# Attention scores and maxima on two 64-row halves of the array, with the mask and the subtraction of the maxima as matmuls

## The edit

- q and k stacks now have the four products twice: two row halves of 64 rows with the same content. A score tile uses one half, by its column c; the order of the four columns in a group is 0, 2, 1, 3, which puts the first and the second of a pair on different halves.
- Minus the maximum no longer stands in the stacks. A second matmul (a matrix of ones over two rows of maxima, 33 rows high) adds it to each score tile in the same bank.
- A side unit covers two banks, one from each half of the array, and one VectorE instruction takes the maxima of both. The mask of diagonal blocks is added by two narrow bf16 matmuls of 128 columns; the custom VectorE instruction goes.
- Side buffers are two of two banks (three of one before); the output has one bank (two before), copied out column by column. Values are stored 17 wide instead of 32. Loads of the stacks are split into early and late halves; a few constants of the feed-forward stage are loaded later.

```diff
+def load_queries(sp, qk_d, h, stack, cols, loaded):
+
+    for n in range(P // Q4):
+        one = qk_d[n % 2, bass.ds(h * DK, DK), cols]
+        sp.dma_start(stack[0][n * Q4:(n + 1) * Q4, cols].bitcast(F32),
+                     one.unsqueeze(0).to_broadcast([2] + list(one.shape))).then_inc(loaded, 16)
+
+
+def load_keys(sp, qk_d, h, stack, cols, loaded):
+
+    for n in range(P // Q4):
+        sp.dma_start(stack[1][n * Q4:(n + 1) * Q4, cols].bitcast(F32),
+                     qk_d[:, bass.ds(h * DK + D, DK), cols]).then_inc(loaded, 16)
...
+    banks = [(a * CB + r, t) for a in tiles for r in range(CB) for t in range(a + (r == CB - 1))]
     units = []
-    for a in tiles:
-        t0 = a * TOK
-        for r in range(CB):
-            units += [[(a * CB + r, t * TOK, TOK, 0)] for t in range(a + (r == CB - 1))]
-        units.append([(a * CB + 2, t0, 3 * P, 0), (a * CB, t0, P, 3 * P)])
-        if half == 1 and a in tiles[2:]:
-            units.append([(a * CB + 1, t0, 2 * P, 0)])
-        elif a % 2 == 0:
-            units.append([(b * CB + 1, b * TOK, 2 * P, n * 2 * P) for n, b in enumerate((a, a + 1))])
+    for late in range(2):
+        chosen = sorted(((sb_, t) for sb_, t in banks if (t >= NT // 2) == late), key=lambda x: slot(*x))
+        for x, y in zip(chosen[::2], chosen[1::2]):
+            units.append(("rows", (slot(*x), slot(*y)), tuple([(sb_, t * TOK, TOK, 0)] for sb_, t in (x, y))))
+        assert len(chosen) % 2 == 0
+    for a in tiles[::2]:
+        units.append(("odd", a, tuple([(b * CB, b * TOK, P, 0), (b * CB + 2, b * TOK, 3 * P, P)]
+                                      for b in (a, a + 1))))
+    a = tiles[0]
+    units.append(("even", a, tuple([(b * CB + 1, b * TOK, 2 * P, 0), ((b + 1) * CB + 1, (b + 1) * TOK, 2 * P, 2 * P)]
+                                   for b in (a, a + 2))))
     return units
...
 PSUM_SCORES, N_SCORES = 0, 3
-PSUM_SIDE, N_SIDE = 3, 3
-PSUM_OUT = 6
+PSUM_SIDE, N_SIDE = 3, 2
+PSUM_OUT = 7
...
+                def load_rows(half, index):
                     hold(sp, side_used, index + 1, passed)
-                    q_st = stacks[u][0]
-                    at = (1 - half) * (S // 2)
                     for part in range(2):
-                        row = q_st[M_ROW + part:M_ROW + part + 1, at:at + S // 2]
-                        sp.dma_start(row.bitcast(F32),
-                                     neg_rows[part * (NB // 2):(part + 1) * (NB // 2), half].bitcast(F32)
-                                     ).then_inc(rows_loaded, 16)
+                        for pair in range(2):
+                            group = 1 - pair if half == 0 else pair
+                            at = part * (NB // 2) + pair * 2 * CB
+                            sp.dma_start(row_max[group * HP + part:group * HP + part + 1,
+                                                 half * 2:half * 2 + 2].bitcast(F32),
+                                         neg_rows[at:at + 2 * CB].bitcast(F32)).then_inc(rows_loaded, 16)
...
+                        form, at, _ = what
+                        pair = ps[:, bank:bank + 2]
+                        by_tile = part_max[:].rearrange("p (a x) -> p a x", x=CB * REC)
+                        if form == "rows":
+                            x, y = at
+                            last = nc.vector.tensor_reduce(part_max[:, x:y + 1:y - x], pair, AX.X, ALU.max)
+                        elif form == "odd":
+                            last = nc.vector.tensor_reduce(by_tile[:, at:at + 2, REC - 1:REC + 3],
+                                                           pair.rearrange("p b (s k) -> p b s k", k=P),
+                                                           AX.X, ALU.max)
+                        else:
+                            last = nc.vector.tensor_reduce(by_tile[:, at:at + 4, 2 * REC],
+                                                           pair.rearrange("p b (s k) -> p (b s) k", k=2 * P),
+                                                           AX.X, ALU.max)
...
+                def bank_scores(stack, pieces, bank, group):
+
+                    rows = slice(group * HP, (group + 1) * HP)
+                    q_st, k_st = stack
+                    for sb_, t0, w, col in pieces:
+                        masking = t0 + w == (sb_ + 1) * P
+                        mm = nc.tensor.matmul(ps[:, bank, col:col + w], q_st[rows, sb_ * P:(sb_ + 1) * P],
+                                              k_st[rows, t0:t0 + w], start=True, stop=not masking)
+                        if masking:
+                            for n in range(2):
+                                mm = nc.tensor.matmul(ps[:, bank, col + w - P:col + w],
+                                                      shift[rows, (1 - n) * HP:(3 - n) * HP], causal[rows, n],
+                                                      start=False, stop=(n == 1))
+                    return mm
...
+                    def score(g, i):
+
+                        c = ORDER[i]
+                        n = g * CB + i
+                        half, j, kb = tile_of(g, c)
+                        c0 = first_column(j, kb)
+                        group = c // 2
+                        bank = PSUM_SCORES + n % N_SCORES
+                        rows = slice(group * HP, (group + 1) * HP)
+
+                        def product():
+                            wait(pe, probs_made, h * TILES + (n - N_SCORES + 1))
+                            nc.tensor.matmul(ps[:, bank, c0:TOK], k_st[rows, kb * P:(kb + 1) * P],
+                                             q_st[rows, j * TOK + c0:(j + 1) * TOK], start=True, stop=False)
+
+                        def minus_max():
+                            low = slice(group * HP, group * HP + M_ROWS)
+                            nc.tensor.matmul(ps[:, bank, c0:TOK], ones[low], row_max[low, half * 2 + j % 2, c0:TOK],
+                                             start=False, stop=True).then_inc(scores_made, 1)
+
+                        return product, minus_max
+
                     for g in range(NQ):
                         if tile_of(g, CB - 1) == (1, CB - 1, 0):
-                            pe.wait_ge(rows_loaded, h * 64 + 64)
-                        for c in range(CB):
-                            n = g * CB + c
-                            _, j, kb = tile_of(g, c)
-                            c0 = first_column(j, kb)
-
-                            wait(pe, probs_made, h * TILES + (n - N_SCORES + 1))
-                            nc.tensor.matmul(ps[:, PSUM_SCORES + n % N_SCORES, c0:TOK],
-                                             k_st[:, kb * P:(kb + 1) * P], q_st[:, j * TOK + c0:(j + 1) * TOK],
-                                             start=True, stop=True).then_inc(scores_made, 1)
-                            while due and due[0][1][0] <= n:
-                                m, (_, unit) = due.pop(0)
-                                if not unit_kept(unit, h):
-                                    continue
-                                if unit[0] == "max" and unit[1] == 1 and not loaded:
-                                    pe.wait_ge(stack_loaded, h * (16 * LOADS) + 16 * LOADS)
-                                    loaded = True
-                                make(unit, side_bank(m), h, u, side_index(h, m), bank_free(h, m))
+                            pe.wait_ge(rows_loaded, h * 128 + 128)
+                        for p in range(2):
+                            side = None
+                            while due and due[0][1][0] == 2 * g + p and due[0][1][1] == 0:
+                                m, (*_, unit) = due.pop(0)
+                                if unit_kept(unit, h):
+                                    side = m, unit
+                            (product0, max0), (product1, max1) = score(g, 2 * p), score(g, 2 * p + 1)
+                            product0()
+                            if side:
+                                m, (_, ahead, what) = side
+                                if ahead and not seen[0]:
+                                    pe.wait_ge(stack_loaded[0], h * (16 * LOADS) + 16 * LOADS)
+                                    seen[0] = True
+                                if ahead and late_keys(what) and not seen[1]:
+                                    pe.wait_ge(stack_loaded[1], h * (16 * LOADS) + 16 * LOADS)
+                                    seen[1] = True
+                                wait(pe, side_used, side_index(h, m) - (N_SIDE - 1))
+                                bank = side_bank(h, m)
+                                stack = stacks[(u + ahead) % 2]
+                                bank_scores(stack, what[2][1], bank + 1, 1)
+                            max0()
+                            product1()
+                            if side:
+                                bank_scores(stack, what[2][0], bank, 0).then_inc(side_made, 1)
+                            max1()
```

(128 more changed lines are left out.)

153 lines of the change are left out of this document (73 added, 80 removed).

## What the kernel has to compute

```python
x: (1, 4096, 256) f32; 16 heads of 16
q, k, v = split(LN(x) @ w + b)
scores = einsum('bhsd,bhtd->bhst', q, k) / 4
scores = where(triu(k=1), -inf, scores)            # causal
attn = softmax(scores);  out = attn @ v
x = x + LN(out @ w_o + b_o)
h = silu(LN(x) @ w1 * s1) * (LN(x) @ w2 * s2)      # 1024 wide, ternary weights
h = gelu(h @ h1 * sh1);  h = gelu(h @ h2 * sh2)
x = x + LN(h @ w3 * s3)
```

## Baseline

| | before |
|---|---|
| device time, median of 3 | 2680.23 us (2679.71 to 2681.24) |
| span of the profiled execution | 2678.0 us |
| PE busy | 2546.5 us (95%) |
| VectorE (DVE) busy | 1928.1 us (72%) |
| ScalarE (ACT) busy | 1406.4 us (53%) |
| score matmuls (L771) | 2304, 929.4 us busy, mean 414 ns |
| side matmuls (L729) | 2304, 870.0 us busy, mean 401 ns |
| value matmuls (L752) | 4608, 594.0 us busy |
| maxima (L649) | 2176, 1279.7 us busy, mean 638 ns |
| mask on VectorE (L654) | 512, 143.2 us, and 72.9 us to read the result |

### Profiler output for the unedited kernel

The page is one execution under the profiler, slowest core; times in us unless marked ns, Lnnn a source line. Parts: engine busy times, 40 slices in busy tenths (PEclk is TensorE's granted clock), DMA queues, the critical chain, the costliest instruction groups (busy, mean ns, idle before and its releaser), DMA issues. The chain is left out here.

```text
span 2678.0 us, 46735 instructions
## 1 busy us (share of the span) xinstructions
PE 2546.5 (95%) x12866; PEld 1548.7 (58%) x12866; DVE 1928.1 (72%) x4321; ACT 1406.4 (53%) x2729; POOL 169.3 (6%) x524
## 2 busy tenths in 40 slices
PE   6799999999999999999999999999889998999998
PEld 3445555555555545545545554554377887877887
DVE  7598887788878878878778887887365464556544
ACT  2206666666666666666666666666633333323332
POOL 3000100101001001010010100100100000000000
PEclk9959999999999999999999999999999998999999
DMA  5967303213032030330312303110000110010000
GB/s 183 261 226 225 45 1 45 28 19 45 1 46 31 15 46 2 44 46 1 45 16 31 45 1 46 26 21 6 21 26 23 33 32 10 25 33 31 11 1 17
DMA packets 61012, 121.21 MB, mean 45 GB/s; under 512 B 10000, under 2 KB 41232, under 8 KB 57872
## 3 DMA queue, kind: packets, MB, share of 16 engines
q1 hardware_dynamic: 60736, 117.72, 20.8%
HBM read 83.09 MB, written 45.35 MB: 48 GB/s over the span
## 5 line engine op out<-in xcount | busy, mean ns | idle before, releaser
L649 DVE TENSOR_REDUCE a_part_max<-ps 128x1 f32<-128x512 f32 (+3 forms) x2176 | 1279.7, 638 | 327.2 <-PE ps L729 324.0
L616 ACT ACTIVATE a_probs<-ps 128x512 f32<-128x512 f32 (+3 forms) x2304 | 1124.0, 565 | 665.0 <-PE ps L771 664.1
L771 PE MATMUL ps<-q_stack,k_stack 128*128 128x512 f32 (+3 forms) x2304 | 929.4, 414 | 28.4 <-issue 19.8
L729 PE MATMUL ps<-k_stack,q_stack 112*128 112x512 f32 (+3 forms) x2304 | 870.0, 401 | 21.2 <-DMA k_stack<-qk_parts 18.7
L771 PEld LDWEIGHTS ps<-q_stack,k_stack 128*128 128x128 f32 x2304 | 431.3, 190 | 586.1 <-ACT a_probs L616 494.8
L752 PE MATMUL ps<-a_probs,a_v 128*32 128x512 f32 (+3 forms) x4608 | 594.0, 570 | 0.0
L729 PEld LDWEIGHTS ps<-k_stack,q_stack 112*128 112x128 f32 x2304 | 448.7, 196 | 132.7 <-DVE a_part_max L649 28.4
L1152 PE MATMUL ps<-q_stack,ffn_h 128*128 128x512 f32 x1024 | 400.6, 391 | 0.0
L1152 PE MATMUL ps<-k_stack,ffn_h 128*128 128x512 f32 x1024 | 398.7, 389 | 0.0
L593 POOL TENSOR_SCALAR_AFFINE_SELECT a_probs<-a_probs 128x128 f32<-128x128 f32 x512 | 146.9, 292 | 1759.9 <-ACT a_probs L616 1756.9
L1152 PEld LDWEIGHTS ps<-q_stack,ffn_h 128*128 128x128 f32 x1024 | 192.3, 188 | 40.0
(11 more groups left out here) (83 smaller groups left out, 1124.1 us busy)
## 6 DMA issues: line engine op xcount, KB each, us to landing
q_stack<-qk_parts SPq DMA_DIRECT2D x60, 256.0 KB, 10.8
k_stack<-qk_parts SPq DMA_DIRECT2D x60, 256.0 KB, 12.5
qk_parts<-p_hi SPq DMA_DIRECT2D x8, 1024.0 KB, 4.2
qk_parts<-p_lo SPq DMA_DIRECT2D x8, 1024.0 KB, 6.6
v_rows<-p_vst SPq DMA_DIRECT2D x8, 1024.0 KB, 7.8
a_v<-v_rows SPq DMA_DIRECT2D x16, 512.0 KB, 17.7
ffn_h<-raw_h SPq DMA_DIRECT2D x2, 4096.0 KB, 22.0
p_xin<-in_x SPq DMA_DIRECT2D x8, 512.0 KB, 8.2
```

What stands on the lines that cost most here:

```text
L616: nc.scalar.activation(probs[:, n % N_PROBS, c0:TOK], ps[:, PSUM_SCORES + n % N_SCORES, c0:TOK], ACT.Exp, scale=SCALE).then_inc(probs_made, 1)
L649: last = nc.vector.tensor_reduce(part_max[:, sb_, t0 // TOK:t0 // TOK + 1], ps[:, bank, col:col + w - on], AX.X, ALU.max)
L729: mm = nc.tensor.matmul(ps[:, bank, col:col + w], q_st[0:K_MAX, sb_ * P:(sb_ + 1) * P], k_st[0:K_MAX, t0:t0 + w], start=True, stop=True)
L771: nc.tensor.matmul(ps[:, PSUM_SCORES + n % N_SCORES, c0:TOK], k_st[:, kb * P:(kb + 1) * P], q_st[:, j * TOK + c0:(j + 1) * TOK], start=Tru ...
```

## A guess before measuring

TensorE was taken to bound each head: 0.3 to 0.47 us saved in 36 groups of 16 heads, 173 to 271 us, less 30 us for the mask, left 143 to 241 us. Forecast 2485 us, range 2400 to 2590.

## Measured

New time over old: 1.177, so slower.

| | before | after |
|---|---|---|
| device time, median | 2680.64 us (2679.71 to 2681.24) | 3156.91 us (3145.95 to 3158.43) |
| ratio to before | | 1.177, 95% interval 1.175 to 1.179 |
| span of the profiled execution | 2678.0 us | 3156.6 us |
| mean granted clock of TensorE (1 is 2.4 GHz, 0.5 is 1.2 GHz) | 0.969 | 0.900 |

What follows compares the result with a forecast made beforehand.

Steps and rivals of the forecast that it cites:

- The halves of the array work side by side: Matmuls in each head's groups: half-height matmuls alternating between row halves overlap, so twelve cost six slots, 1.44 us.
- The prediction's other side: Full groups: halves do not overlap, twelve matmuls take 2.9 us for 1.9, time about 3220 us; slower had chance 0.15.
- The change saves 0.3 to 0.47 us in each group of four score tiles: Each of 36 groups in 16 heads: TensorE saves 0.3 to 0.47 us, 173 to 271 us before the mask.
- twelve of half height, in pairs, 1.44 to 1.6 us: TensorE per group: six slots give 1.44 us; issuing 24 loads and matmuls at 0.066 us each gives 1.6 us.
- ScalarE's total per group (2.4 us): ScalarE per group: four times 0.6 us is 2.4 us, under the new group time of 2.75 us.
- the saving that was expected (143 to 241 us in all): All heads: group savings of 173 to 271 us minus 30 us for the mask leave 143 to 241 us.
- The loads: Stack loads between heads and ahead of the first: no cost given; a few us saved ahead of the first head.
- The clock: TensorE's granted clock: the prediction had no term for it.
- 30 us for the mask (64 narrow matmuls a head): Mask of diagonal blocks in each head: 64 narrow matmuls at an estimated 0.03 us each, 30 us deducted from the saving.
- VectorE's 1.2 us for the maxima of two banks: Side units: two banks' maxima take 1.2 us, 66 times per head, 79 us; VectorE does not become the bound.
- a little waiting: Shared maximum banks, two double ones for three single ones: may cost a little waiting, no size given.

## Looking back

### Why the prediction was wrong

The prediction said 2485 us with a range of 2400 to 2590; measured were 3156.91 us. Two of its steps failed: it put the loads of the query and key stacks at nothing, and it expected each full group of four score tiles to become shorter, which they did not. The main cause of the slowdown is the form of the loads of the query and key stacks. Each transfer of 32 rows has two as the outer dimension of its source (for the queries a repeat), and the transfers kept 2 of 16 DMA engines busy (share 0.127, 54 GB/s). The load of the next head's stacks was not done when that head's maxima were due, and TensorE waited 263 us for it, with its clock lowered besides; the first head began 42 us late in the same way. With the same bytes in transfers of 16 rows, at 148 GB/s, the kernel took 2796.12 us instead of 3156.91: 361 of the 476 us.

- **The halves of the array work side by side: right.** Pairs of matmuls on different halves start within 10 ns of each other. With the two matmuls of each maxima unit put on the half of the score tile beside them (and stack loads of 16 rows) the kernel took 3093.01 us for 2796.12. The Trainium skill, "TensorEngine Tiling (Array Packing)", section "Key Properties", says that different tiles of the array can load weights and multiply in parallel; the trace agrees. The prediction's other side, no overlap and 3220 us, came close to the measured time by luck: its reason, halves that do not overlap, is wrong.
- **"The change saves 0.3 to 0.47 us in each group of four score tiles": wrong, there was no saving.** A full group took 3.14 us after and 3.07 before. The matmuls themselves were sized well: the prediction gave twelve of half height, in pairs, 1.44 to 1.6 us, and in a run where the wait was gone (and two of the twelve with it) they took 1.6 us, where the eight of the kernel before took 2.1 with their start. But the prediction compared only ScalarE's total per group (2.4 us) with the group. The chain counts: a score tile is finished one slot (0.23 us) later, by its second matmul, then comes 0.5 us of exponential, and only then is one of three banks free for the fourth tile, 0.68 us after the third. In the kernel with 16-row loads, half of the exponentials left out brought the group from 3.14 to 2.93 us and the time from 2796.12 to 2706.3 us; the kernel before with the same half left out only went from 2680.83 to 2670.36. With four score banks, for which half of the maxima was left out, the group took 2.59 us and the kernel 2534.3 us. The last head, most of whose groups have no maxima in either kernel, separates the two: the same eight matmuls took 3.06 us a group with three banks and 2.29 with four. So the saving that was expected (143 to 241 us in all) went into the wait for a bank; that a kernel with all its maxima could keep it was not tried.
- **The loads: left out.** The prediction named neither the doubled bytes nor the form of the transfers, although both can be read from the change. The kernel before had only 18.7 us of waiting for its stacks, and this hid how close behind the loads the maxima of the next head came.
- **The clock: left out.** The mean granted clock of TensorE fell from 0.969 to 0.900, which makes 631 us at the 1.2 GHz level for 166 before. In the gap looked at, 14 us of waiting for the stacks, it was 0.64, and 0.82 in the ten us behind it. With 16-row loads the time at that level was 268 us.
- **30 us for the mask (64 narrow matmuls a head): too much by what the trace shows.** With 16-row loads the four groups of a head that hold most of the mask's matmuls (8 to 16 each, 50 of 64) took 3.33, 3.24, 3.15 and 3.34 us where others took 3.14: 0.5 us a head, 8 us in all. A part may hide in the wait for a bank; no run took the mask out.
- **VectorE's 1.2 us for the maxima of two banks: right**, measured 1.221 us; its busy time fell from 1928 to 1794 us. That the shared banks of the maxima cost "a little waiting" was right too: TensorE waited 21 us for VectorE to empty them, where it had waited 1 us before.

What the remaining 115 us consist of was not taken apart by a run. The first exponential comes as early as before (200.6 and 201.4 us), so it is lost in the heads. The trace of the kernel with 16-row loads offers: 31 us more of waiting for the rows of maxima (32.6 for 1.3); 102 us more at the lower clock, worth up to 51 us; and groups longer by 0.07 us, at an estimated 30 full ones in each of 16 heads 34 us. Where the time goes can be counted from the starts of the values. With 16-row loads a head took 116.9 us for 109.2 before (means of the 14 heads between the first and the last). Of these 7.7 us, 3.7 lie in the three groups around the change of head, where the wait for the rows and the low clock are, 1.6 in the four groups ahead of them, and 2.4 in the other 29. The last head, where the kernel before has shorter groups without maxima, lost 13.5 us, the first 3.2, and what follows the last values took 8.8 less. An earlier preparation of the maxima did not shorten the wait for their rows and gave 2823.14 us, so what the wait and the clock behind it cost stays open.

### What to carry to other kernels

When a diff changes the shape of a transfer, read the outer dimension of both sides: at a size of two, 14 of 16 DMA engines stood idle here though each transfer kept its 256 KB, and the loss shows as a low DMA share together with a long wait. When TensorE gets faster, count how long a PSUM bank is held from the first matmul to the end of the reader, not only the reader's total: with three banks for four tiles, the fourth tile started 0.45 us late in each group. A gain on paper of 0.3 to 0.47 us a group was kept only when a bank came free in time.

### What was not expected of the hardware

- The 32-row transfer with an outer dimension of two moved 54 GB/s at a DMA share of 0.127, and its issues in the queue took 4.5 us each in the median for the queries, where the 16-row transfers took 0.37 us, so what the queue issues behind them came late as well: in one head the load of the values 55 us after the first load of the stacks, where it came 17 us after it with 16 rows.
- A gap of 14 us with the granted clock falling cost more than itself: the next matmuls lasted 0.79 and 0.63 us, where matmuls of that shape lasted 0.50 (the first after the values) and 0.39 at full clock. With gaps of only 3.2 and 2.3 us at a head's start the mean clock over 14.5 us was still 0.55.
